# The last six tiles of a token-mixing tail: VectorE's multiply-adds replaced by broadcast products that TensorE sums

### What does this kernel compute?

```python
H_res = sinkhorn_log(H_res_logits)                 # 50 rounds of row and column normalisation
H_res = (1.0 - g) * I + g * H_res
x_mixed = jnp.einsum('btij,btjc->btic', H_res, x_streams)
y_distributed = jnp.einsum('btc,btn->btnc', y, H_post)
return (x_mixed + y_distributed).reshape(B, T, nC)  # and the residual x is added to it
```

### What does the change do?

ScalarE's terms now cover tiles 10 and 11 of the last six, and VectorE takes tiles 12 to 15. VectorE no longer adds: for each tile and stream it writes one product of 512 columns, `y`'s stream k repeated four times by `hg`'s column k repeated 128 times, into one of six slots in the space of `bg`. TensorE adds base and products in four PSUM banks that nothing else uses by then (`p_gu`, `p_m1`, `p_m2`). The bases of the four tiles are put in first, then two of VectorE's terms for each one of ScalarE's. VectorE copies tiles 12 and 13 out, ScalarE tiles 14 and 15 after 11.

```diff
-ACT_LATE = 3
+ACT_LATE = 2
+DVE_TILES = (12, 13, 14, 15)
+DVE_OUT, ACT_OUT = (12, 13), (14, 15)
+DVE_TERMS = 6
...
+            def dve_term(n):
+                flat = bg[:].rearrange("p g n -> p (g n)")
+                return flat[:, n % DVE_TERMS * 2 * D:(n % DVE_TERMS + 1) * 2 * D].bitcast(F32)
+            def dve_sum(t):
+                bank = (p_gu[:, 0], p_gu[:, 1], p_m1, p_m2)[t - DVE_TILES[0]]
+                return bank.rearrange("p w n -> p (w n)") if t < DVE_TILES[2] else bank[:]
...
+                for t in ACT_OUT:
+                    act.wait_ge(dterm_used, 4 * (t - DVE_TILES[0] + 1))
+                    nc.scalar.copy(tail_mix(t), dve_sum(t)).then_inc(mix_sb, 1)
...
-                finish(mixing(range(EARLY + ACT_LATE, NT), in_tail))
+                for n, t in enumerate(DVE_TILES):
+                    for k in range(4):
+                        at = 4 * n + k
+                        wait(dve, dterm_used, at + 1 - DVE_TERMS)
+                        nc.vector.tensor_tensor(
+                            dve_term(at).rearrange("p (i c) -> p i c", i=4),
+                            tail_y(t)[:, k * P:(k + 1) * P].unsqueeze(1).broadcast_to([P, 4, P]),
+                            hg[:, t, :].rearrange("p (i j) -> p i j", j=4)[:, :, k].unsqueeze(2)
+                            .broadcast_to([P, 4, P]), ALU.mult).then_inc(dterm_up, 1)
+                    if n and DVE_TILES[n - 1] in DVE_OUT:
+                        dve.wait_ge(dterm_used, 4 * n)
+                        nc.vector.tensor_copy(tail_mix(DVE_TILES[n - 1]), dve_sum(DVE_TILES[n - 1])).then_inc(mixed, 1)
...
+                def begin(t, sums):
+                    if t >= NT - T1:
+                        pe.wait_ge(base_up, N1)
+                    pe.wait_ge(tail_in[group_of[t]], loaded[group_of[t]])
+                    nc.tensor.matmul(sums, ident32[:], tail_mix(t), start=True, stop=False)
+                def add_dve_term(at):
+                    pe.wait_ge(dterm_up, at + 1)
+                    nc.tensor.matmul(dve_sum(DVE_TILES[at // 4]), ident32[:], dve_term(at), start=False,
+                                     stop=(at % 4 == 3)).then_inc(dterm_used, 1)
...
+                for t in DVE_TILES:
+                    begin(t, dve_sum(t))
+                for n in range(2):
+                    t = EARLY + n
+                    wait(pe, mix_sb, t - 1)
+                    begin(t, p_y[:, t % 2, :])
+                    for k in range(4):
+                        add_dve_term(8 * n + 2 * k)
+                        add_dve_term(8 * n + 2 * k + 1)
+                        add_term(t, k)
```

More of the change, by code:

```diff
@@ L332, in build @@
             tail_in = [sem(f"tail_in{g}") for g in range(len(GROUPS))]
-            tail_out, hg_up, term_up, term_used, mix_sb = (
-                sem(n) for n in "tail_out hg_up term_up term_used mix_sb".split())
+            tail_out, hg_up, term_up, term_used, mix_sb, dterm_up, dterm_used = (
+                sem(n) for n in "tail_out hg_up term_up term_used mix_sb dterm_up dterm_used".split())
             gate_e, eye_up = sem("gate_e"), sem("eye_up")
@@ L497, in _ @@
                     tail_store(t, mix_sb, t + 1)
[L498 to L502, removed]
+                for n in range(2):
+                    tail_store(DVE_OUT[n], mixed, n + 1)
+                    tail_store(EARLY + n, mix_sb, EARLY + n + 1)
+                for n, t in enumerate(ACT_OUT):
+                    tail_store(t, mix_sb, EARLY + ACT_LATE + n + 1)
                 sp.wait_ge(tail_out, NT * 16)
@@ L1047, in gated @@
                     dve.wait_ge(hg_up, GROUPS.index(group) + 1)
[L1049 to L1065, removed]
                 def finish(turns):
@@ L1566, in _, with add_term @@
                 project(N1 - 1)
-                def mix(t):
+                def begin(t, sums):
[3 more added lines that the diff above has]
+                    nc.tensor.matmul(sums, ident32[:], tail_mix(t), start=True, stop=False)
+                def add_term(t, k):
+                    pe.wait_ge(term_up, t * 4 + k + 1)
+                    nc.tensor.matmul(p_y[:, t % 2, :], ident32[:], term[:, (t * 4 + k) % TERMS, :],
+                                     start=False, stop=(k == 3)).then_inc(term_used, 1)
+                def add_dve_term(at):
+                    pe.wait_ge(dterm_up, at + 1)
+                    nc.tensor.matmul(dve_sum(DVE_TILES[at // 4]), ident32[:], dve_term(at), start=False,
+                                     stop=(at % 4 == 3)).then_inc(dterm_used, 1)
+                for t in kept[:EARLY]:
                     wait(pe, mix_sb, t - 1)
-                    pe.wait_ge(tail_in[group_of[t]], loaded[group_of[t]])
-                    nc.tensor.matmul(p_y[:, t % 2, :], ident32[:], tail_mix(t), start=True, stop=False)
+                    begin(t, p_y[:, t % 2, :])
                     for k in range(4):
[L1573 to L1579, removed]
+                        add_term(t, k)
                     if t == 1:
```

### What does the profiler show before the change?

The page is one execution under the profiler, slowest core; times in us unless marked ns, Lnnn a source line. Parts: engine busy times, 40 slices in busy tenths (PEclk is TensorE's granted clock), DMA queues, the critical chain, the costliest instruction groups (busy, mean ns, idle before and its releaser), DMA issues. The chain is left out here.

```text
span 688.2 us, 17162 instructions
## 1 busy us (share of the span) xinstructions
PE 608.6 (88%) x5346; PEld 429.8 (62%) x5346; DVE 468.8 (68%) x2325; ACT 292.0 (42%) x675; POOL 176.8 (26%) x207
## 2 busy tenths in 40 slices
PE   6995388799899999999989999998999997899308
PEld 2443244598599589679759869957967974343003
DVE  4772665334044229858857885994986897899996
ACT  2453663444252153143224325314324423899208
POOL 6466488632023004104103203200410320000000
PEclk9999689899999999999999999999999999699758
DMA  8879985853722722642452262272254256111002
GB/s 282 267 239 367 338 283 144 186 153 103 188 52 61 178 74 60 149 118 60 118 148 51 73 177 64 66 197 63 60 142 102 65 194 224 37 46 55 37 0 92
DMA packets 78117, 91.43 MB, mean 133 GB/s; under 512 B 48844, under 2 KB 56140, under 8 KB 78036
## 3 DMA queue, kind: packets, MB, share of 16 engines
q1 hardware_dynamic: 71572, 76.66, 39.1%
q0 software_dynamic: 3200, 8.50, 4.0%
q10 hardware_dynamic: 3264, 5.24, 2.3%
HBM read 72.47 MB, written 17.89 MB: 131 GB/s over the span
## 5 line engine op out<-in xcount | busy, mean ns | idle before, releaser
L596 POOL TENSOR_TENSOR acts<-prod,acts 128x256 f16<-128x256 f32 (+1 forms) x88 | 61.0, 696 | 340.7 <-ACT acts L649 340.6
L1368 PE MATMUL p_y<-wd,acts 128*128 128x512 f16 (+1 forms) x528 | 119.1, 379 | 0.0
L989 DVE TENSOR_TENSOR hr<-hr,inv 128x48 f32<-128x48 f32 (+1 forms) x588 | 108.2, 224 | 0.0
L1308 PE MATMUL p_gu<-xs,wg 128*128 128x256 f16 (+1 forms) x768 | 94.4, 273 | 7.2 <-issue 6.6
L988 DVE RECIPROCAL inv<-sums 128x12 f32<-128x12 f32 (+1 forms) x588 | 98.2, 208 | 0.0
L986 DVE TENSOR_REDUCE sums<-hr 128x12 f32<-128x48 f32 (+1 forms) x588 | 97.4, 206 | 0.6
L1308 PE MATMUL p_gu<-xs,wu 128*128 128x256 f16 (+1 forms) x768 | 94.5, 273 | 0.0
L1080 DVE SCALAR_TENSOR_TENSOR prod<-p_gu,sil 128x256 f32<-128x256 f32 x64 | 27.2, 425 | 96.5 <-ACT sil L694 93.4
L1368 PEld LDWEIGHTS p_y<-wd,acts 128*128 128x128 f16 (+1 forms) x528 | 50.3, 98 | 55.2
L1308 PEld LDWEIGHTS p_gu<-xs,wg 128*128 128x128 f16 (+1 forms) x768 | 73.9, 101 | 16.2 <-issue 8.7
L1574 PE MATMUL p_y<-term,ident 128*128 128x512 f32 x104 | 55.8, 659 | 31.5 <-ACT term L875 31.0
(11 more groups left out here) (174 smaller groups left out, 870.1 us busy)
## 6 DMA issues: line engine op xcount, KB each, us to landing
bg<-b_tab SPq DMA_DIRECT2D x60, 344.0 KB, 4.6
ad<-a_tab SPq DMA_DIRECT2D x64, 88.0 KB, 2.4
ag<-a_tab SPq DMA_DIRECT2D x72, 64.0 KB
xT<-in_xT SPq DMA_DIRECT2D x4, 1024.0 KB, 7.6
bd<-b_tab SPq DMA_DIRECT2D x64, 64.0 KB, 2.3
base_tok<-base_sb SPq DMA_DIRECT2D x14, 256.0 KB, 4.6
stage<-in_b1t SPq DMA_DIRECT2D x4, 816.0 KB, 10.6
b_tab<-tab_out SPq DMA_DIRECT2D x8, 408.0 KB, 4.9
```

The costliest lines, as they stand in the source:

```text
L596: pool.tensor_tensor(acts[0:m, 1, f, :], prod[0:m, (par * FT + f) % 2, :], acts[0:m, 0, f, :], ALU.subtract).then_inc(act_lo, 1)
L989: yield nc.vector.tensor_tensor(h, h, inv[:, tiles].unsqueeze(3 if rows else 2).broadcast_to(shape), ALU.mult)
L1308: nc.tensor.matmul(slot[0:m, tab, :], w[:, sw, i, f * P:f * P + m], xs1[:, par, sx, i, :], start=(k == 0 and i == 0), stop=(k == 2 and i = ...
L1368: nc.tensor.matmul(p_y[:, t, :], acts[0:m, sx, i, t * P:(t + 1) * P], wd[0:m, sw, i, :], start=(i == 0 and k == 0), stop=False)
```

### What were the times without the change?

| what | value |
|---|---|
| median of 3 executions | 695.22 us (690.47 to 695.86) |
| the profiled execution: time, span | 689.84 us, 688.2 us |
| granted TensorE clock, mean | 0.95 of full |
| TensorE matmul busy | 608.6 us (88%) |
| VectorE busy | 468.8 us (68%) |
| ScalarE busy | 292.0 us (42%) |
| GpSimd busy | 176.8 us (26%) |

### Did it help?

Change in run time: +1.6%.

The changed kernel takes 705.53 us (median of 4 executions, 704.28 to 706.86), the kernel before 694.24 us (median of 4, 690.47 to 695.86). The ratio is 1.0159, with a 95% interval of 1.0122 to 1.0195: slower by 1.6%, some 11 us. The profiled execution spans 705.3 us, against 688.2 us of the one before.

What follows compares the result with a forecast made beforehand. TensorE bounds the tail: from 670.05, additions of 3.4 and 19.7 us end at 693.2, three copies at 695.0, a 2.4 us store at 697.4, 9.2 us later than before. Predicted 704.4 us, range 699 to 708.

Steps and rivals of the forecast that it cites:

- The main cause: Behind the last gate TensorE makes 25 additions against 14, 11 more, or 9.5 us.
- VectorE's saving buys nothing: In the tail VectorE needs 11 us for 16 products but waits for TensorE, so its shorter work gains nothing.
- The price of a product: On VectorE a 512-column product with f32 inputs takes 0.69 us, so the first addition begins near 670.05, not 670.69.
- The price of an addition: On TensorE a term of 512 f32 columns is two matmul records of 0.43 us, 0.86 us at full clock.
- The path before: In the kernel before, TensorE sets the end of the last 19 us, through matmuls until the copy at 685.18.
- The clock: Behind the gate, two TensorE additions at 1.72 us, 3.4 us, then 23 at 0.86 us, 19.7 us.
- The copies: Behind the last addition ScalarE copies three tiles in turn, three times 0.58 us, before one; the store takes 2.4 us.
- The way to the other side: TensorE's clock stays high and two copies hide behind matmuls: 6.4 us later, about 701.6 us; within 1% had chance 0.2.

### Why was the prediction right?

The forecast was 704.4 us in a range of 699 to 708, slower by over 1% with a chance of 0.78. Measured were 705.53 us against 694.24, ratio 1.0159 (1.0122 to 1.0195). In this part the last gate is the VectorE instruction that writes the mixing matrix of the last six tiles, and the tail is the stretch from it to the end of the kernel: 19.2 us before, 29.5 us after. A base is what a tile's mix is added to.

**The main cause.** The change moves the adding of VectorE's tiles to TensorE, which had hardly any time for it: before, its additions ran from 670.69 to 685.15 us, the last one released by ScalarE's last term at 683.96, while VectorE was done with its three tiles near 683 us. Behind the last gate TensorE had 14 f32 additions of 512 columns and now has 25; at the full clock each is 0.86 us (two records of 0.43). This stretch grew from 14.46 us to 23.93 us, 9.5 of the 10.3 us by which the tail grew. Now TensorE alone sets the end: between its additions it never waits, while ScalarE waits 4.9 us in its terms for it. With 8 of the additions left out (the output then lacks them), and the products still written, the additions took 16.84 us, the tail fell from 29.5 to 23.1 us, and the whole kernel was slower than before by 0.6% only (ratio 1.0060, 1.0027 to 1.0093). With the new split of tiles but the old multiply-adds it took 696.76 us, ratio 1.0017 (0.9982 to 1.0053). Its tail was 21.2 us, set by VectorE. So the way of adding carries the loss, not the split.

**That VectorE's saving buys nothing.** The forecast said that VectorE's shorter work would end in waiting for TensorE. VectorE's busy time in the tail did fall, from 13.6 us to 10.2 us of products and 1.4 us of copies, and it waited 4.2 us for TensorE before the copies. Giving it 8 useless products, 5.5 us, left gate to end at 29.3 us, where it had been 29.5.

**The price of a product.** A 512-column multiply was put at 0.69 us from another instruction of the same size. That one was an addition with one input in PSUM, so that it would hold for two broadcast inputs was assumed; they took 687 ns. The Trainium skill, VectorE: DVE Perf Modes, section "The TRN2 errata", has (N+151)/0.96 ns for an fp32 `tensor_tensor` add, an estimate of 691 ns at 512 columns; the trace, with a multiply, agrees within 4 ns.

**The price of an addition.** The Trainium skill, FP8 and Floating Point Precision, section "TensorE Precision Notes", says that true FP32 takes four passes through the array. The trace agrees: 0.857 us at 2.4 GHz is 2,057 clocks for 512 columns, 4.0 per column.

**The path before, a step that missed.** The forecast said that TensorE set the end of the kernel before. It was close to that, but ScalarE wrote its 12 terms and one copy without a break from 669.36 to 683.96 us, some 1.2 us for each term (9.45 us for 8), where an addition at the full clock takes 0.86. TensorE, late at first, had caught up, and waited 0.87 us with its last weight load for the last term. So 11 more additions or 9.5 us, as the forecast counted, fits the measured 9.5 us in part by luck: the stretch before was 14.5 us by ScalarE's pace, and 14 additions at the full clock are only 12.0 us.

**The clock, a term mis-sized.** The forecast counted two additions at half clock, then 23 at 0.86 us, 23.1 us in all; it was 23.9. Three additions were slow: they took 5.0 us, and the clock, which had fallen to 0.50 near 657.5 us, rose only near 681.4, 4.5 us after the first addition began. Before, it had risen near 674.2, 3.5 us after the first. The slow start also came to count only with the change: before, TensorE caught up with ScalarE behind it (argued from the trace, not run), while in the changed kernel nothing can make it up. There it cost 2.2 us of the tail, as the kernel with 28 useless matmuls in TensorE's idle time shows, whose clock stayed at 1.00.

**The copies, nearly sized.** Two more copies behind the last addition and a store were put at 4.2 us from the last addition to the end; they took 4.5. With VectorE copying all its tiles this was 3.0 us.

**What was luck.** The tail was put at 9.2 us longer and came out 10.3 us longer. The forecast also added its 9.2 us to a median of 695.22 us, and the kernel before was measured at 694.24; so 704.4 lies only 1.1 us under the measured time, while the difference, 11.3 us by the medians, was missed by 2.1.

**The way to the other side.** The forecast's way to a tail only 6.4 us longer needed the clock to stay up through TensorE's idle time and the copies to hide behind additions. Neither happened: the bases of VectorE's four tiles were done by 651.4 us, and the clock fell near 657.5. With 28 useless matmuls in the idle time the clock stayed at 1.00 and the tail shrank to 27.3 us, still 8.1 us over the 19.2 us of before. With the copies moved to VectorE as well an estimate by subtraction leaves about 26 us (27.3 less 1.4), near the forecast's 25.6 (19.2 and 6.4); that was not run.

**What was not foreseen** is the spread ahead of the tail. The profiles differ by 17.1 us, of which 6.8 arose before the tail and lie within the spread between executions: the kernel before alone ran from 689.88 to 697.87 us in 19 executions, and profiled kernels with much the same work there had their last gate anywhere from 669.0 to 675.8 us. The tails' 10.3 us and the measured 1.59% of 694 us, 11.0 us, agree within the interval. What moves the gate was not pursued.

### What carries over to other kernels?

Before work is handed from one engine to another, find the engine that sets the end of that very stage, and how much time each other engine has left in it; fewer and wider instructions on an engine that waits are worth nothing if each adds one on the engine that doesn't. Here an f32 sum through an identity matrix cost TensorE 0.86 us for 512 columns at the full clock, while the four accumulating VectorE instructions of 128 columns that it stands in for cost 1.15 us in all and spared the product. When two profiles are compared, line them up at the event where the changed stage begins; the raw spans here would have blamed the change for 6.8 us that lie within the spread between executions of one kernel.

### What did the runs show of the hardware?

- TensorE's clock changed some time after TensorE's work did, in both directions. In the changed kernel TensorE fell idle at 652.3 us and the clock fell near 657.5. With 26 useless matmuls put into its idle time before the gate it fell idle at 669.1, took up work at 671.4 with the clock at 1.00, and the clock still fell near 672.4, in the midst of work, and came back near 675.8. With 28 such matmuls the gap was 0.6 us, not 2.3, and the clock stayed at 1.00. Both are single executions; that the longer gap brought the fall is the likely reading, not more.
- How long the clock stayed low behind the gate differed between executions with the same additions on TensorE: the first three took 5.03 us in the changed kernel, 4.89 with 8 products more on VectorE, and 4.50 with all four copies on VectorE.
- Reading `y` four times over and one number 128 times over, as stride-0 inputs, took VectorE 687 ns for 512 columns. The nearest f32 instruction of that width without broadcast, with one input in PSUM, took 686 ns; two plain inputs in SBUF were not measured at this width.
